# A four-layer graph network on one core: epsilon inside the layernorm statistics, masks on ScalarE, the label table as bf16 parts, and a new order of all engines

## The chip, the cores and the metric

One Trainium2 chip, one of its NeuronCores. The metric is the device time of one launch in microseconds. Engines are called PE (TensorE), PEld (its weight loads), DVE (VectorE), ACT (ScalarE), POOL (GpSimd) and SP (the engine that issues most DMAs).

## The reference, cut to what matters

`x` is (64, 128, 256) fp32: 64 graphs of 128 nodes. `adj` is (64, 128, 128) int32 with values 0 and 1. Four blocks follow one another, each `x = x + block(relu(layernorm(x)), adj)`.

```python
# block 0, three layers l; mask0 = adj > 0 or diagonal
scores = leaky(si[:, :, None] + sj[:, None, :] + attn_b[l])       # masked with -inf
h = layernorm(x + softmax(scores) @ x, g1[l], beta1[l])
x = layernorm(h + gelu(h @ W1[l] + b1[l]) @ W2[l] + b2[l], g2[l], beta2[l])
# block 1: one head, mask adj == 0 -> -1e9, out = elu(attention @ Wh)
# block 2: 8 heads of 32, mask -> -1e30, out = relu(att @ xh)
# block 3
out = feature + einsum('bni,doi->bno', feature, weights)
out = out + take(bias, graph, axis=0).sum(axis=2)                  # bias is (16, 256)
```

`layernorm` is `(x - mean) * rsqrt(var + 1e-5)`. In block 3 `graph` is `adj`, so each node needs, for each of 16 labels, how often it stands in its row; those counts times `bias` are added.

## The kernel before, in words

**Tiling.** Block 0 works on segments of two graphs. A graph's 128 nodes lie on the partitions. There are 96 segments: 64 graphs by 3 layers in pairs. Segments go through in groups of 12 (4 pairs of graphs, layer by layer); one group is one iteration, eight in all. The first and the last iteration are written out, the six between are a hardware loop (`eng.Fori`, L520). Blocks 1 to 3 work on 4 graphs at a time; this is called a tail here. There are 16 tails, two to an iteration. The first 15 use `work[0]`, the last uses `work[1]`, whose buffers lie in those of block 0.

**The order.** Each engine runs its instructions in program order. `schedule()` makes that order: it walks slots (one per segment) and, in each slot, the numbers h from 0 to T - 1 = 399. Every step has a number in the table at the head of the file; a step of the main part (`M_...`) with number h + 400 j belongs to a segment j slots ahead, a step of the tail with number h + 400 k belongs to phase k of the tail (six phases, so a tail lasts six slots). Numbers order the steps of one engine only; between engines semaphores do it. Slots of an iteration are called here by their tail phase: phases 0 to 5 of the first tail, then 0 to 5 of the second. A slot is counted from one `M_SCORES` matmul on PE to the next.

**What stands in a slot.** PE: `FF1_AT` (four blocks of 12 matmuls, L1435), `FF2_AT` (four of 8, L1454, the first with 8 more from L1459) and `FF2_LOW_AT` (four of 4, L1469), `M_SCORES` (L1293, L1296), `M_ET` and `M_HT` (transposes, L1288), `M_AGG` (L1303). fp32r operands are split into a high and a low part; that is why FF1 is three products. ACT: `GELU_AT` (L929), `GH_AT` (L941), `M_T` (L820), `M_EXP` (L826), copies out of PSUM (L831, L838). POOL: `GL_AT` (L774), `M_HTL` (L751), the inverse square roots `M_..._RS` and `N_RS` (L725 adds epsilon to the variance, L727 raises to -0.5), `M_X1` (L738), the masks (L715 and L718 for block 0, L762 for a tail). DVE: `M_N2` (statistics, L958 to L964), `M_XN` (L985), `M_XB` (L994), `M_HTH` (L1049), `M_RECIP` (L1032), `M_HP` (L1037 and statistics), `M_HN` (L970), `M_MAX` (L1027). For a new pair of graphs (four slots of twelve, those of phases 5, 0, 1 and 2) DVE has also `M_LN0` (statistics of x) and `M_Z0` (normalise, Relu, four dot products, L970 to L1020), and POOL a mask and `M_X1`.

**The steps that the change touches or the prediction names.**

- `rsqrt` (POOL, L722): two instructions with a semaphore wait between them. `mask0` (L709) and `tail` at h = 0 (L753): int32 adjacency to a bf16 mask of 0 or -1e30, added to scores by PE with `identb` (L1293) and by DVE (L1127, `G2_SUM`).
- Tail phases 0 and 1: `COUNT_AT`, `TREE_AT` (DVE, L1064 to L1077) count labels; `N_AT`, `N_Z` normalise; `G1_...` is block 1. `N_AT[0]` waits for `M_X1` of POOL (L738), which waits for `M_XB`.
- Phase 2: `G2_V` (PE, L1375), `G2_V_COPY` (ACT L891, then DVE L1118 and L1119), `G2_BT` (PE, L1380), then the scores' row vector goes out to HBM and comes back spread over partitions (SP).
- Phases 3 to 5: four rounds g, two buffers of `u`: `G2_SUM`, `G2_LEAKY`, `G2_MAX` (DVE, L1127, L1135, L1141), `G2_EXP` (ACT, L899), `G2_ET` (PE transposes, L1288), `G2_ET_COPY` (ACT, L905), `G2_AGG` (PE, L1392), `G2_AGG_COPY` (ACT, L908). `G2_ET[g]` waits for `G2_EXP[g]` and for `G2_AGG_COPY[g-1]`.
- Phase 5: `G2_BACK` (PE), `G2_X3` (DVE), `G3_CNT` (PE, L1407: four transposes of the counts), `G3_CNT_COPY` (ACT, L914), `N_ZT[2]` (PE), `G3_OUT` (PE, L1416 and L1417: per graph two fp32 products with `Wg3` and one with `table`).

```python
for k in range(KC):
    pe.matmul(o, w.qT[:, k, g * P:(g + 1) * P], Wg3[:, k, :], start=(k == 0), stop=False)
i = pe.matmul(o, w.cntT[:, g * P:(g + 1) * P], table[:, :], start=False, stop=True)
```

## Time and profile before

| | |
|---|---|
| median of 3 runs | 2177.06 us (2172.4 to 2178.13) |
| the profiled execution's own time | 2174.12 us |
| its span, first to last instruction | 2172.4 us |
| mean granted TensorE clock | 0.954 |
| busy share PE / PEld / DVE / ACT / POOL | 90% / 82% / 76% / 71% / 49% |
| one iteration in the middle (714.92 to 970.14) | 255.2 us |

The span is 1.7 us under the execution's own time. A busy share is an average over slots with different limits, so the slots are read one by one. In a row of the timeline the first number is the start, the second the time to the end of the last instruction of the group; matmuls overlap, so what a group costs PE is the distance to the start of the next group. A note in brackets is the idle time of the engine before the row and what ended it.

### The profile page before, as it was taken

The numbers are of one execution on the slowest core, as the hardware profiler recorded it, in microseconds if no ns is written. First come the engines' busy times: TensorE is split into PE (matmuls) and PEld (weight loads), VectorE is DVE, ScalarE is ACT, GpSimd is POOL, SyncE is SP. The second block draws the span as 40 slices with busy tenths as digits, with TensorE's granted clock in tenths as the row PEclk, the third lists the DMA queues.
The fourth block names the chain that finished last, engine by engine and source line by source line (L and its number), as shares of the span: only waits on it lengthen the run. The fifth ranks groups of instructions, "written<-read, shape, count | busy, mean of one in ns | idle before, by whom it ended". The sixth has DMA issues, their size and how long they took to land.

```text
span 2172.4 us, 44933 instructions
## 1 busy us (share of the span) xinstructions
PE 1959.6 (90%) x14885; PEld 1792.2 (82%) x14885; DVE 1643.6 (76%) x5344; ACT 1543.3 (71%) x4018; POOL 1056.8 (49%) x1229
## 2 busy tenths in 40 slices
...
DMA packets 69437, 79.98 MB, mean 37 GB/s; under 512 B 4348, under 2 KB 59716, under 8 KB 69188
## 3 DMA queue, kind: packets, MB, share of 16 engines
...
q14 instruction: 119, 0.97, 0.1%
...
## 4 chain that ended last, share of the span: by engine, by line
PE 42%; ACT 26%; DVE 17%; issue 7%; POOL 4%; DMA 1%; ACTq 0%; POOLq 0%; DVEq 0%
PE ps L1435 13%; ACT u L899 7%; PE ps L1454 7%; PE ps L1288 5%; PE ps L1416 3%; PE ps L1469 3%; ACT gf L929 3%; DVE u L1064 3%; ACT L929 3%; ACT z L905 3%; PE ps L1303 2%; PE ps L1375 2%; PE ps L1417 2%; POOL gl L774 2%; ACT gh L941 2%
## 5 line engine op out<-in xcount | busy, mean ns | idle before, releaser
L774 POOL TENSOR_TENSOR gl<-gf,gh 128x512 fp32r<-128x512 f32 x384 | 521.3, 1360 | 536.8 <-ACT gh L941 533.9
L929 ACT ACTIVATE gf<-ps,cols 128x256 f32<-128x256 f32 x768 | 311.8, 482 | 80.0 <-PE ps L1435 78.7
L1435 PE MATMUL ps<-hTh,W1h 128*128 128x256 f32 x1536 | 337.2, 302 | 16.8 <-issue 12.7
L1435 PE MATMUL ps<-hTh,W1l 128*128 128x256 f32 x1536 | 317.6, 289 | 0.0
L1435 PE MATMUL ps<-hTl,W1h 128*128 128x256 f32 x1536 | 317.3, 289 | 0.0
L1454 PE MATMUL ps<-W2h,gh 128*128 128x258 f32 x1536 | 271.8, 300 | 3.3 <-ACT gh L941 1.8
L1435 PEld LDWEIGHTS ps<-hTh,W1h 128*128 128x128 f32 x1536 | 245.2, 197 | 22.9 <-issue 17.3
L1469 PE MATMUL ps<-W2h,gl 128*128 128x258 f32 x1536 | 253.5, 296 | 4.6 <-POOL gl L774 4.6
L1454 PE MATMUL ps<-W2l,gh 128*128 128x258 f32 x1536 | 248.0, 284 | 0.0
L1435 PEld LDWEIGHTS ps<-hTh,W1l 128*128 128x128 f32 x1536 | 245.9, 196 | 0.0
L1435 PEld LDWEIGHTS ps<-hTl,W1h 128*128 128x128 f32 x1536 | 245.5, 196 | 0.2 <-POOL hTl L751 0.2
L941 ACT ACTIVATE gh<-gf 128x512 fp32r<-128x512 f32 x384 | 230.5, 632 | 8.1 <-issue 7.9
L1454 PEld LDWEIGHTS ps<-W2h,gh 128*128 128x128 f32 x1536 | 217.6, 192 | 19.1 <-DVE wx L985 7.8
L727 POOL TENSOR_TENSOR rstd<-ve,mhalf 128x2 f32<-128x2 f32 (+1 forms) x269 | 210.5, 782 | 21.1
L1469 PEld LDWEIGHTS ps<-W2h,gl 128*128 128x128 f32 x1536 | 209.2, 192 | 9.6 <-POOL gl L774 5.1
L1454 PEld LDWEIGHTS ps<-W2l,gh 128*128 128x128 f32 x1536 | 212.7, 191 | 0.0
L751 POOL TENSOR_TENSOR hTl<-hT,hTh 128x512 fp32r<-128x512 f32 x96 | 123.0, 1281 | 163.1 <-DVE hTh L1049 163.1
L899 ACT ACTIVATE u<-u,nmxT 128x128 f32<-128x128 f32 x480 | 185.6, 393 | 1.6 <-DVE nmxT L1141 1.4
L849 ACT ACTIVATE qT<-ps 128x512 f32<-128x512 f32 x90 | 49.1, 596 | 172.9 <-PE ps L1288 172.9
L1127 DVE SCALAR_TENSOR_TENSOR u<-u,srcT,neg 128x128 f32<-128x128 f32 x480 | 154.6, 392 | 14.9 <-DMA u<-target_rows 14.7
L1025 DVE COPY idleV<-idleV 128x1 f32<-128x1 f32 x96 | 14.3, 149 | 197.8 <-ACT tE L820 197.5
L929 ACT ACT_TABLE_LOAD x110 | 141.1, 1283 | 12.4 <-DVE cols L1254 10.4
...
## 6 DMA issues: line engine op xcount, KB each, us to landing
...
```

What stands on the lines that cost most here:

```text
L727: pool.tensor_tensor(rstd[i][:, :], ve[i][:, :], mhalf[:, 0:ng[i]], ALU.pow).then_inc(out_ready.sem, 1)
L751: pool.tensor_tensor(hTl[c.s % 2][:, :, :], hT[c.s][:, :, :], hTh[c.s % 2][:, :, :].bitcast(F32), ALU.subtract).then_inc(hTl_ready.sem, 1)
L774: pool.tensor_tensor(gl[:, (FP * o + p) % NS, :], gf[:, (FP * o + p) % NG, :], gh[:, (FP * o + p) % NS, :].bitcast(F32), ALU.subtract).the ...
L899: i = act.activation(w.u[:, g % 2, hd, :], w.u[:, g % 2, hd, :], ACT.Exp, bias=w.nmxT[:, g % 2, hd:hd + 1], accum_out=w.ssumT[:, g, hd:hd ...
L905: act.activation(w.z[:, c * C:(c + 1) * C], ps[:, w.bank + c, :], ACT.Copy).then_inc(w.eT2_ready.sem, 1)
L929: i = act.activation(gf[:, (FP * o + p) % NG, c * CM:(c + 1) * CM], ps[:, FF1 + p % 2, c * CM:(c + 1) * CM], ACT.Gelu, bias=b1T[:, l, 2 * ...
L941: act.activation(gh[:, (FP * o + p) % NS, :], gf[:, (FP * o + p) % NG, :], ACT.Copy).then_inc(gh_ready.sem, 1)
L1127: i = dve.scalar_tensor_tensor(w.u[:, g % 2, hd, :], w.u[:, g % 2, hd, :], w.srcT[:, g, hd:hd + 1], w.neg1[:, g, :], ALU.add, ALU.add)
L1288: ins = pe.transpose(ps[:, bank, i * P:(i + 1) * P], src(i), identf)
L1435: ins = pe.matmul(ps[:, FF1 + p % 2, c % 2 * CM:(c % 2 + 1) * CM], w[:, l, k, c * P:(c + 1) * P], v[s % 2][:, k, :], start=(i == 0 and k = ...
L1454: pe.matmul(y[g], gh[:, r, m:m + P], w[:, l, c, :], start=(w is W2h and c == 0), stop=False, skip_group_check=True)
L1469: ins = pe.matmul(ps[:, FF2 + g, 0:DX], gl[:, r, m:m + P], W2h[:, l, c, :], start=False, stop=(c == FC - 1), skip_group_check=True)
```

## The change

1. **Epsilon.** Each statistics tile gets nine numbers a row in place of six. The third triple is (0, 0, D x 1e-5), set once; the aggregation then yields variance plus epsilon, and POOL's addition (L725) and its semaphore are gone: 272 instructions.
2. **Masks.** ACT forms `Relu(-1e30 * adj + 1e30)` in place of POOL (32 of 256 elements, 16 of 512). The mask has the other sign, so PE multiplies with `minusb` (-1 on the diagonal) and DVE subtracts. POOL keeps the product with `offdiag`, and loses 48 carrier instructions.
3. **Label table.** The table is loaded three times, at partitions 0, 32 and 64, and made in place into three bf16 parts that sum to it. ACT repeats the counts five times as bf16 (`cntR`, 320 elements), PE transposes them by bf16 matmuls with `identb`, and one bf16 matmul with 80 rows replaces the fp32 one with 16.
4. **Order.** Almost every number of the table at the head of the file is another.

```diff
-N_AT = (268, 744, 2191)
+N_AT = (275, 805, 2250)
...
-G2_EXP = (1511, 1761, 1905, 2010)
+G2_EXP = (1492, 1726, 1961, 2060)
...
+        minusb = sb("minusb", [P, P], BF16)
+        amount = sb("amount", [P, 1])
+        TK = 64 + NLAB
+        table = sb("table", [TK, D])
+        tableb = sb("tableb", [TK, D], BF16)
...
-        st6 = [sb(f"st6{i}", [P, ng[i], 6])[:, :, :] for i in range(4)]
+        st6 = [sb(f"st6{i}", [P, ng[i], 9])[:, :, :] for i in range(4)]
...
-                small.append((table[0:NLAB, :], L3_bias))
+                for t in range(3):
+                    small.append((table[32 * t:32 * t + NLAB, :], L3_bias))
...
                 pool.wait_ge(*mv_ready(seg, k))
-                pool.tensor_tensor(ve[i][:, :], mv[i][:, :, 1], epsG[:, 0:ng[i]], ALU.add).then_inc(ve_ready.sem, 1)
-                pool.wait_ge(*ve_ready(seg, k))
-                pool.tensor_tensor(rstd[i][:, :], ve[i][:, :], mhalf[:, 0:ng[i]], ALU.pow).then_inc(out_ready.sem, 1)
+                pool.tensor_tensor(rstd[i][:, :], mv[i][:, :, 1], mhalf[:, 0:ng[i]], ALU.pow).then_inc(out_ready.sem, 1)
...
+                    act.activation(neg0[c.s][:, :, :], adjM[:, :, :], ACT.Relu, scale=MASKED,
+                                   bias=amount[:, 0:1]).then_inc(neg_part.sem, 1)
...
+                    act.activation(w.neg1[:, :, :], w.adjT[:, :, :], ACT.Relu, scale=MASKED,
+                                   bias=amount[:, 0:1]).then_inc(w.neg1_ready.sem, 1)
...
+                if h == G3_CNT:
+                    act.wait_ge(*w.cnt_ready(q, 2))
+                    act.activation(w.cntR.rearrange("p g (a v) -> p g a v", v=NLAB),
...
-                    act.activation(w.cntT, ps[0:NLAB, w.bank, :], ACT.Copy).then_inc(w.cntT_ready.sem, 1)
+                    act.activation(w.cntT, ps[0:TK, w.bank, :], ACT.Copy).then_inc(w.cntT_ready.sem, 1)
...
+            def eps_triple(i):
+                dve.memset(st6[i][:, :, 6:8], 0.0)
+                dve.memset(st6[i][:, :, 8:9], D * EPS)
...
-                        i = pe.transpose(ps[0:NLAB, w.bank, g * P:(g + 1) * P], w.cnt[:, g, :], identf)
+                        i = pe.matmul(ps[0:TK, w.bank, g * P:(g + 1) * P], w.cntR[:, g, :], identb[:, :], start=True, stop=True)
...
-                    i = pe.matmul(o, w.cntT[:, g * P:(g + 1) * P], table[:, :], start=False, stop=True)
+                    i = pe.matmul(o, w.cntT[:, g * P:(g + 1) * P], tableb[:, :], start=False, stop=True)
```

Where instructions move, in the order of the built programs. Line numbers of the change are 16 higher on DVE and 4 to 9 higher on ACT.

**DVE, phase 0 of the first tail**, from `M_N2` (`st<-ps`) to `M_HP` (`wh<-ps`); `st<-xt` is `N_AT[0]`, `wx<-wx` is `M_XB`, and L970 with L1020 (L986 with L1036) are the ends of `M_Z0`. Before:

```order
L958 BN_STATS st<-ps 128x6 x2
...
L985 SCALAR_TENSOR_TENSOR wx<-ps,mv,gamma 128x258 x2
L970 TENSOR_SCALAR xc<-xc,mv,rstd 128x2x128 x2
...
L1020 TENSOR_SCALAR xc<-xc,attb 128x2
L994 SCALAR_TENSOR_TENSOR wx<-wx,rstd,betab 128x258 x2
L1048 REGISTER_ALU
L1049 CAST hTh<-hT 128x512
L1081 REGISTER_ALU
L958 BN_STATS st<-xt 128x6 x4
...
L1037 SCALAR_TENSOR_TENSOR wh<-ps,rsum,xc 128x256 x2
```

And in the change:

```order
L986 TENSOR_SCALAR xc<-xc,mv,rstd 128x2x128 x2
...
L1036 TENSOR_SCALAR xc<-xc,attb 128x2
L1074 REGISTER_ALU
L1080 TENSOR_SCALAR u<-adjT 128x512 x8
L995 REGISTER_ALU
L974 BN_STATS st<-ps 128x6 x2
...
L1001 SCALAR_TENSOR_TENSOR wx<-ps,mv,gamma 128x258 x2
L1048 RECIPROCAL rsum<-ssum 128x2
L1010 SCALAR_TENSOR_TENSOR wx<-wx,rstd,betab 128x258 x2
...
L974 BN_STATS st<-xt 128x6 x4
...
L1053 SCALAR_TENSOR_TENSOR wh<-ps,rsum,xc 128x256 x2
```

`M_Z0` has moved from between `M_XN` and `M_XB` to ahead of `M_N2`, in front of the label comparisons; `N_AT[0]` still stands ahead of `M_HP`.

**DVE, phase 2**, the end of `M_Z0`, `M_XB` and the four `G2_V_COPY` (`srcT`). Before:

```order
L1119 TENSOR_TENSOR srcT<-ps,batt 128x8
L970 TENSOR_SCALAR xc<-xc,mv,rstd 128x2x128 x2
...
L1020 TENSOR_SCALAR xc<-xc,attb 128x2
L994 SCALAR_TENSOR_TENSOR wx<-wx,rstd,betab 128x258 x2
L1118 COPY dstT<-ps 128x8
L1119 TENSOR_TENSOR srcT<-ps,batt 128x8
```

And in the change:

```order
L1036 TENSOR_SCALAR xc<-xc,attb 128x2
L974 BN_STATS st<-ps 128x6 x2
...
L1001 SCALAR_TENSOR_TENSOR wx<-ps,mv,gamma 128x258 x2
L1136 COPY dstT<-ps 128x8
L1137 TENSOR_TENSOR srcT<-ps,batt 128x8
L1048 RECIPROCAL rsum<-ssum 128x2
L1010 SCALAR_TENSOR_TENSOR wx<-wx,rstd,betab 128x258 x2
L1065 CAST hTh<-hT 128x512
L1136 COPY dstT<-ps 128x8
```

The first-layer stretch no longer stands between the second and the third of the copies for which `G2_BT` waits.

**ACT, phase 5**, from the copies of round 2 on; `z<-ps` is `G2_ET_COPY`, `u,ssumT` is `G2_EXP`, `qT<-ps` is `G2_AGG_COPY`, `gf` is `GELU_AT`. Before (the first row is the copy of round 2):

```order
L905 ACTIVATE z<-ps 128x512 x2
L941 ACTIVATE gh<-gf 128x512
L899 ACT_TABLE_LOAD
L899 ACTIVATE u,ssumT<-u,nmxT 128x128 x8
L908 ACTIVATE qT<-ps 128x2x128
L941 ACTIVATE gh<-gf 128x512
L820 ACTIVATE tE<-ps,xc 128x128 x2
L905 ACTIVATE z<-ps 128x512 x2
L929 ACT_TABLE_LOAD
L929 ACTIVATE gf<-ps,cols 128x256 x2
L908 ACTIVATE qT<-ps 128x2x128
```

And in the change:

```order
L909 ACTIVATE z<-ps 128x512 x2
L903 ACTIVATE u,ssumT<-u,nmxT 128x128 x8
L912 ACTIVATE qT<-ps 128x2x128
L938 ACT_TABLE_LOAD
L938 ACTIVATE gf<-ps,cols 128x256 x2
L909 ACTIVATE z<-ps 128x512 x2
L950 ACTIVATE gh<-gf 128x512
L938 ACTIVATE gf<-ps,cols 128x256 x2
L912 ACTIVATE qT<-ps 128x2x128
```

The copy of round 3 (the second `z<-ps`) now stands behind a table load and a GELU pair. On PE, `G2_ET[2]` has moved from the end of phase 4 to behind the two FF1 blocks of phase 5.

## Rows read from the trace of the kernel before

**Rows 1.** The page, part 1: busy us, share of the span, instructions.
```profile
PE 1959.6 (90%) x14885; PEld 1792.2 (82%) x14885; DVE 1643.6 (76%) x5344; ACT 1543.3 (71%) x4018; POOL 1056.8 (49%) x1229
```
**Rows 2.** Windows: us; PE, PEld, DVE, ACT, POOL busy; PEclk, DMA, GB/s.
```profile
714.92:733.68 18.76, 14.70 (x120) 14.39 (x120) 15.82 (x58) 10.29 (x22) 15.49 (x21) 0.95 0.27 78
733.68:760.03 26.35, 24.96 (x165) 23.30 (x165) 22.99 (x78) 16.43 (x42) 12.71 (x16) 0.90 0.02 6
760.03:786.96 26.93, 22.68 (x146) 21.09 (x145) 18.43 (x74) 16.09 (x37) 17.88 (x21) 0.87 0.09 22
802.32:820.82 18.50, 17.96 (x170) 16.82 (x168) 16.23 (x44) 18.44 (x61) 8.63 (x10) 1.00 0.20 72
820.82:849.74 28.92, 26.68 (x205) 21.93 (x203) 17.18 (x48) 22.29 (x56) 12.30 (x14) 1.00 0.00 1
849.74:864.18 14.44, 14.44 (x120) 14.29 (x119) 12.28 (x42) 10.29 (x22) 9.11 (x10) 1.00 0.24 73
```
**Rows 3.** Waits of PE: us in total, times, longest us.
```profile
PE ps L1288 <- ACT qT L908: 46.9, 45, 3.8
PE ps L1293 <- DVE wh L1037: 34.8, 11, 4.1
PE ps L1380 <- DVE srcT L1119: 14.9, 8, 2.0
```
**Rows 4.** Timeline of PE, phase 5: counts, output products, a bf16 matmul.
```profile
835.03 0.60 PE L1407 MATMUL ps<-resI,cnt 128*16 128x128 f32 x4
...
844.06 0.69 PE L1417 MATMUL ps<-table,u 16*128 16x256 f32 x2
844.68 1.13 PE L1416 MATMUL ps<-Wg,qT 128*128 128x256 f32 x4
...
849.74 0.28 PE L1293 MATMUL ps<-neg,identb 128*128 128x256 bf16 x1
849.86 0.61 PE L1296 MATMUL ps<-resI,xc 128*128 128x128 f32 x4
```
**Rows 5.** Timeline of PE behind the loop's jump: the same step twice.
```profile
763.57 0.63 PE L1435 MATMUL ps<-hTh,W1l 128*128 128x256 f32 x2
...
766.83 0.40 PE L1435 MATMUL ps<-hTh,W1l 128*128 128x256 f32 x2
```
**Rows 6.** Timeline of DVE, phase 0: `M_N2`, `M_Z0` from 724.98 to `M_XB`, `N_AT[0]`.
```profile
723.05 0.75 DVE L958 BATCH_NORM_STATS2 st<-ps 128x6 f32<-128x256 f32 x2
...
724.98 1.03 DVE L970 TENSOR_SCALAR xc<-xc,mv,rstd 128x256 f32<-128x256 f32 x2
...
728.27 0.88 DVE L994 SCALAR_TENSOR_TENSOR wx<-wx,rstd,betab 128x258 f32<-128x258 f32 x2
...
730.70 1.41 DVE L958 BATCH_NORM_STATS2 st<-xt 128x6 f32<-128x256 f32 x4 [1.21 <-POOL xt L738]
```
**Rows 7.** Timeline of ACT, phase 5: two copies, a table load, a GELU pair.
```profile
821.83 1.10 ACT L905 ACTIVATE z<-ps 128x512 f32<-128x512 f32 x2
...
823.46 1.28 ACT L899 ACT_TABLE_LOAD   x1
...
831.52 0.84 ACT L929 ACTIVATE gf<-ps,cols 128x256 f32<-128x256 f32 x2
```
**Rows 8.** Groups by form: busy us, mean ns; idle before.
```profile
L1417 PE MATMUL ps<-table,xc 16*128 16x256 f32 x8 | 4.9, 710 | 0.0
L762 POOL TENSOR_SCALAR neg<-wh 128x512 bf16<-128x512 int32 x1 | 1.9, 1927 | 0.1
L725 POOL TENSOR_TENSOR ve<-mv,epsG 128x2 f32<-128x2 f32 x224 | 59.3, 265 | 132.9 <-DVE mv L964 132.9
L727 POOL TENSOR_TENSOR rstd<-ve,mhalf 128x4 f32<-128x4 f32 x45 | 45.4, 1008 | 3.5
L1135 DVE SCALAR_TENSOR_TENSOR u<-u 128x1024 f32<-128x1024 f32 x60 | 78.8, 1314 | 0.5
L1135 DVE SCALAR_TENSOR_TENSOR xc<-xc 128x1024 f32<-128x1024 f32 x4 | 4.9, 1226 | 0.1
```

More of the change, by code:

```diff
@@ L30 @@
 MASKED = -1e30
-FF1_AT = (0, 17, 227, 245)
-GELU_AT = (105, 132, 328, 374)
-GH_AT = (172, 192, 383, 437)
-GL_AT = (198, 240, 304, 493)
-FF2_AT = (313, 329, 454, 541)
-FF2_LOW_AT = (322, 507, 527, 583)
-M_N2, M_N2_RS, M_XN, M_XB, M_X1 = 139, 201, 193, 258, 212
-M_LN0, M_LN0_RS, M_Z0, M_MASK = 44, 145, 252, 167
-M_SCORES, M_T, M_MAX, M_EXP = 372, 464, 363, 538
-M_ET, M_ET_COPY, M_RECIP = 632, 646, 669
-M_AGG, M_HP, M_N1_RS, M_HN = 695, 673, 721, 855
-M_HT, M_HT_COPY, M_HTH, M_HTL = 1041, 1056, 1067, 1017
@@ L57 @@
-COUNT_AT = (20, 133, 429, 441)
-TREE_AT = (356, 445)
-N_AT = (268, 744, 2191)
-N_RS = (284, 937, 2210)
-N_Z = (319, 766, 2249)
-N_ZT = (423, 1039, 2323)
-N_ZT_COPY = (428, 971, 2379)
-G1_V = (499, 517, 529, 576)
-G1_V_COPY = (515, 536, 548, 554)
-G1_SCORES, G1_T, G1_MAX, G1_EXP = 582, 626, 496, 630
-G1_ET, G1_ET_COPY, G1_RECIP, G1_AGG, G1_ELU_EXP, G1_ELU = 653, 651, 631, 707, 677, 738
-G2_V = (1057, 1059, 1071, 1089)
-G2_V_COPY = (974, 1023, 1061, 1066)
-G2_BT, G2_BT_COPY = 1109, 1075
-G2_SUM = (1253, 1450, 1581, 1901)
@@ L73 @@
-G2_LEAKY = (1306, 1474, 1785, 1925)
-G2_MAX = (1342, 1510, 1854, 1951)
-G2_EXP = (1511, 1761, 1905, 2010)
-G2_ET = (1531, 1842, 1952, 2140)
-G2_ET_COPY = (1593, 1799, 1975, 2086)
-G2_AGG = (1650, 1906, 2009, 2181)
-G2_AGG_COPY = (1769, 1908, 2019, 2124)
-G2_BACK, G2_X3 = 2200, 2184
-G3_CNT, G3_CNT_COPY, G3_RES = 2229, 2180, 2312
-G3_OUT = (2341, 2343, 2350, 2365)
-G3_SUM = (2317, 2373)
+FF1_AT = (80, 89, 222, 231)
+GELU_AT = (71, 96, 312, 342)
+GH_AT = (88, 176, 376, 417)
+GL_AT = (174, 337, 380, 403)
@@ new lines @@
+FF2_AT = (303, 328, 536, 557)
+FF2_LOW_AT = (385, 535, 577, 580)
+M_N2, M_N2_RS, M_XN, M_XB, M_X1 = 160, 125, 202, 257, 196
+M_LN0, M_LN0_RS, M_Z0, M_MASK, M_DIAG = 4, 98, 55, 168, 179
+M_SCORES, M_T, M_MAX, M_EXP = 394, 424, 406, 571
+M_ET, M_ET_COPY, M_RECIP = 625, 654, 646
+M_AGG, M_HP, M_N1_RS, M_HN = 676, 704, 870, 838
+M_HT, M_HT_COPY, M_HTH, M_HTL = 995, 1044, 1067, 1119
+COUNT_AT = (64, 159, 416, 436)
+TREE_AT = (391, 439)
+N_AT = (275, 805, 2250)
+N_RS = (365, 846, 2188)
+N_Z = (329, 848, 2256)
```

121 lines of the change are left out of this document (78 added, 43 removed).

## The prediction

> **What bounds the kernel now.** I read the page's shares first. PE is busy for 90% of the span, DVE for 76% and ACT for 71% [rows 1], so PE is the first candidate and its work and its gaps are what can be won. An average hides the slots, so the windows come next [rows 2]. They are cut at each `M_SCORES`; the rows are phases 0, 1, 2, 4 and 5 of the first tail and phase 0 of the second. A slot without tail work on PE takes 14.44 us, all of it PE (849.74 to 864.18). Three things stand out against it. The slot of phase 0 of the first tail has the same PE work, 14.70 us, and lasts 18.76. Phases 1 and 2 of that tail last 26.35 and 26.93 us, with granted clocks of 0.90 and 0.87. Phase 5 lasts 28.92 us with 2.2 us of PE idle, and in phase 4 ACT is busy 18.44 of 18.50 us. The pattern repeats in all six iterations of the loop at about 255 us each, and nearly so in the one written out behind it.
>
> The list of waits names the gaps [rows 3]: `M_SCORES` on `M_HP` of DVE (34.8 us in 11 times, up to 4.1 each), `G2_BT` on `srcT` of DVE (14.9 us in 8), and transposes on `G2_AGG_COPY` of ACT (46.9 us in 45). The first two belong to the slots of new graphs, where DVE is nearly full (22.99 of 26.35 us in phase 1 [rows 2]). A gap costs more than itself: behind the loop's jump the FF1 pairs run at the lower of TensorE's two levels (1.2 instead of 2.4 GHz) and a group that takes 0.40 us takes 0.63 [rows 5]. The timelines then give the order inside the slots [rows 4, 6, 7].
>
> **The table's product.** In phase 5 the fp32 product of counts and table costs PE 0.62 us a graph (844.06 to 844.68), and it stands in an unbroken stream of PE work [rows 4]. One bf16 matmul of 256 columns in the same stream costs 0.12 us (849.74 to 849.86). That is the nearest row; bounds are 0.12 and 0.31, half of the fp32 pair. I take 0.12: 0.50 us a graph, 2.0 us a tail. The four count transposes take 0.60 us [rows 4]; four bf16 matmuls of 128 columns take 0.3 at most, if a half of a 256-column one and its weight load lie behind each other. So 2.3 us of PE a tail, two tails an iteration: 4.6 us. The repeat of the counts and the copy of 80 rows instead of 16 are ACT's, about 0.5 us each by the copies of 512 elements (1.10 us for two [rows 7]); they sit under FF1 and AGG of phase 5, where ACT is idle for 6.6 of 28.92 us. Gone cover would cost 0.5 us a tail.
>
> **Epsilon.** 272 additions of 265 ns leave POOL [rows 8]. The aggregation reads nine numbers a row for six, which I cost at nothing (bounds 0 and 0.05 us a row, some 3 us on DVE over the whole run, mostly in slots where DVE idles). On POOL's side the saving lies beside PE work everywhere but in the last tail, where three normalisations stand on the chain: 0.8 us.
>
> **Masks.** ACT takes 0.4 to 0.6 us for each of 48; in phases 0 and 1 it is idle for 8.5 and 9.9 us [rows 2], so nothing in the loop. In front of the last tail POOL's mask of 1927 ns [rows 8] is followed by a low part for which PE waits; there 1.9 us goes. In the first iteration the three loads of the table and its five small DVE steps lie under weight preparation: nothing, at most 3 us.
>
> **DVE in phase 0.** Now `M_N2` starts 8.1 us into the slot (723.05), `M_Z0` takes 724.98 to 728.27, and after `M_XB` and `M_HTH` DVE waits 1.21 us for `M_X1` of POOL before `N_AT[0]` at 730.70; `M_HP` follows, and `M_SCORES` stood idle for it 4.1 us [rows 2, 3, 6]. The change puts `M_Z0` ahead of `M_N2`. From `M_N2` to `M_HP` 3.3 us fall away; ahead of it 3.0 us are added, of which about 1.5 fill time in which DVE waited (it idles 18.76 - 15.82 = 2.9 us in this slot, 1.2 of it for POOL). Net 1.8 us earlier; PE's wait shrinks from 4.1 to 2.3. `N_AT[0]` with its wait for POOL still stands ahead of `M_HP`, so the wait does not go. I leave the clock loss of phase 1 (0.10 of 26.35 us) as it is.
>
> **DVE in phase 1.** `M_Z0` moves ahead of `G1_MAX`, for which ACT's exponentials and then PE's `G1_ET` wait: 3.0 us later. `M_LN0` moves into the wait for `M_T`, and `M_T` comes 1.4 us sooner since `N_ZT[0]` stands behind one FF1 block, not two. I take these as even: 0, with bounds of 2 us either way.
>
> **DVE in phase 2.** The stretch no longer stands ahead of the last `G2_V_COPY`. The wait of `G2_BT`, 2.0 us in each iteration [rows 3], goes, and with it one of the two spells at the lower clock in this slot; 0.13 of 26.93 us is 3.5 us lost to the clock, half of it 1.75. The gap behind the jump (rows 5 start at it) and its spell stay. Together 3.75 us.
>
> **ACT and PE in phases 4 and 5.** This is where the new order costs. Round 3's copy `z` now stands behind a table load (1.28 us [rows 7]) and a GELU pair (0.84 us [rows 7]). From `G2_AGG_COPY[2]` on PE has `G2_ET[3]` and two low blocks, 16 matmuls that I take at the 0.12 us of rows 4, 1.9 us, and then waits for a copy that starts at 2.1 us and takes 1.1: 1.3 us new (3.2 less 1.9). `G2_BACK` waits 0.2 us less. `N_Z[2]` has lost `M_XN` as cover for the 1.0 us of POOL's power [rows 8], and `N_ZT[2]` comes some 1.3 us earlier in PE's stream (`M_HT` and `FF2_LOW[0]`, eight matmuls, no longer stand ahead, and the counts are shorter), of which the 0.3 us of the epsilon addition and the slack there take part: 0.7 us new, between 0 and 1.3. Sum 1.7 to 1.8 us a tail, taken as 1.7, 3.4 an iteration. `G2_ET[2]` only changes slot.
>
> **The sum.** An iteration: -4.6 - 1.8 - 3.75 + 3.4 = -6.75 us. Seven iterations have these slots: -47.3. The last two tails have no such cover: 2.3 us for the one, and for the very last 3.9 (its table products are 4.9 us [rows 8], at the lower clock, and become 1.0), with 0.8 and 1.9 from above, -9 in all. Total -56.3 us. The profiled execution took 2174.1 us, so 2117.8; the median of the runs shown, 2177.06, lies 2.9 us above it, and I forecast **2121 us**.
>
> **A rule weighed.** The same DVE operation on two SBUF operands takes 1314 ns on average and 1226 ns in the last tail, where POOL is nearly idle [rows 8]: 7% that goes with POOL's activity. The Trainium skill (SBUF — State Buffer, Who interferes with whom) says that a DVE instruction with two SBUF inputs and a GpSimd instruction that reads SBUF lock each other out of one shared port. By that rule the masks and additions that leave POOL would shorten DVE where it is full; the trace agrees with its sign. What the rows give: 7% of DVE's 57 us in phases 0 to 2, cut by a seventh as POOL's work is, 0.6 us an iteration, 4 us in all, and the sum would be -60. I keep -56, as not all of that DVE work has two operands in SBUF.
>
> **Rivals.**
> *DVE is off the path in the new slots.* If `M_HP` comes in time in phase 0, the remaining 2.3 us go, and the clock spell of phase 1 (2.6 us): 4.9 us x 7 = 34 more, **2087 us**. For it: the slot holds 15.8 us of DVE work against 14.7 of PE, only 1.1 over. Against: `M_X1` and `N_AT[0]` are still ahead.
> *The order gives nothing.* Only the table and the end count: -4.6 x 7 - 9 = -41, **2136 us**; with phase 1 losing its 2 us as well, 2150.
> *ACT becomes the bound in the rounds.* Phases 4 and 5 keep ACT busy for 40.7 of 47.4 us, and it now stands before `z` of round 2 until PE has done two FF1 blocks. If `G2_ET[3]`, `G2_AGG[3]` and `G2_BACK` each wait for a load and GELU pair (2.1 us), a tail loses 6.3 us instead of 1.7: 4.6 x 14 = 64 us more, **2185 us**, slower than before. It decides from 4.0 us more a tail (56 / 14). Against: ACT has no more table loads than before in these two phases, and the waits there now are 0.5 to 1.2 us each.
> *The bf16 product is no cheaper than half.* At 0.31 us a graph it saves 0.19 less, 0.8 us a tail: 2133 us; the change would do its work at a smaller size.
>
> **How the numbers follow.** The forecast has 0.45 with the cheaper-by-less case in it, DVE off the path 0.22, the order giving nothing 0.18, no change 0.05, ACT the bound 0.10. What a measurement of this kernel can tell from no change is 0.3%, 6.5 us. Faster 0.85, same 0.05, slower 0.10. The range goes from 2085 (the first rival) to 2160 (the second with 10 us for the unknown costs of phases 1 and 5); outside lie the slower case, no change, and a little below.
>
> **What would show it.** In the profile after: L1417's successor a single bf16 matmul with 0.12 us to its neighbour, phase 5 near 28.3 us, `M_SCORES` of phase 0 idle for 2 to 3 us, no idle ahead of `G2_BT`, new idle ahead of `G2_AGG[3]`, an iteration of some 248 us. An iteration over 253 us, or PE idle of more than 5 us in phase 5, would make it wrong.

## The result

The change brings the kernel from 2177.6 to **2110.3 us** (median of 4 runs each, 2107.6 to 2116.4 for the change), a ratio of 0.9696 [0.9675, 0.9716]. The profiled execution took 2110.2 us, 63.9 less than that of the kernel before; its span is 2108.5 us at a mean granted clock of 0.969.

Part 1 of the page of the change:

```profile
PE 1898.5 (90%) x14821; PEld 1767.1 (84%) x14821; DVE 1661.1 (79%) x5361; ACT 1575.2 (75%) x4082; POOL 910.2 (43%) x863
```

Against [rows 1] PE has 61 us less to do, POOL 147 us; ACT has 32 and DVE 17 us more. Windows of the first five of the six slots in [rows 2], same columns:

```profile
697.91:715.62 17.71, 14.77 (x121) 14.32 (x120) 15.63 (x58) 11.34 (x24) 10.39 (x12) 1.00 0.27 83
715.62:743.23 27.61, 25.63 (x165) 23.84 (x166) 24.90 (x83) 16.84 (x43) 11.31 (x12) 0.88 0.02 6
743.23:766.22 22.99, 21.09 (x147) 19.55 (x146) 16.48 (x70) 15.57 (x37) 11.54 (x12) 0.93 0.03 10
781.92:799.97 18.05, 17.23 (x162) 16.08 (x160) 16.45 (x45) 17.93 (x50) 9.77 (x8) 1.00 0.22 72
799.97:827.58 27.61, 24.56 (x209) 22.10 (x208) 18.72 (x52) 23.04 (x67) 11.39 (x10) 1.00 0.01 2
```

The iteration in the middle lasts 248.7 us (697.91 to 946.60) instead of 255.2. Phases 0, 2 and 5 are shorter, phase 1 is not. Phases 1 and 2 vary from one iteration to the next with the clock behind a gap (25.9 to 27.6 and 22.5 to 25.4 us), so the table uses means over seven iterations. "Start" ends where the iterations behind the first begin (an `M_SCORES` of phase 0), "end" follows the last `M_SCORES`.

| us | start | seven iterations | end | phase 0 | 1 | 2 | 3 | 5 | 7 | 8 | 11 |
|---|---|---|---|---|---|---|---|---|---|---|---|
| before | 204.3 | 1755.8 | 212.2 | 19.2 | 26.0 | 26.3 | 15.4 | 28.9 | 23.3 | 20.0 | 28.9 |
| change | 200.1 | 1713.0 | 195.4 | 17.9 | 26.7 | 23.7 | 15.7 | 27.6 | 23.1 | 20.1 | 27.6 |

(Phases 6 to 11 here are phases 0 to 5 of the second tail. The 19.2 us of phase 0 before are 18.8 in six iterations and 21.9 in the first; in the change it is 17.7 in six and 19.0 in the first.) Up to the first `M_SCORES` the profiles of the kernels below differ by 3 us (12.9 to 16.3 us), and up to the end of the start by 6 us (200.0 to 205.7), without a pattern, so the -4.2 is not shown to be an effect.

The granted clock rose with the change, from 0.954 to 0.969 over the span. Taking each slot's length times the part by which its granted clock is below 1, phases 0 to 2 lost 5.6 us an iteration to the lower clock before and lose 3.2 in the change, an estimate from the granted clock of each slot.

Waits of PE in the change, as [rows 3]:

```profile
PE ps L1317 <- ACT qT L912: 27.8, 31, 3.2
PE ps L1322 <- DVE wh L1053: 24.6, 10, 3.0
...
PE ps L1421 <- ACT z L909: 16.2, 17, 1.0
PE ps L1317 <- DVE wh L986: 15.5, 8, 2.6
PE ps L1317 <- ACT u L872: 14.3, 7, 2.4
```

`M_SCORES` waits 10 us less in all, and `G2_BT` waits only in the last tail. Other waits are new or have grown: `G2_AGG` for the copies of `G2_ET_COPY` (16.2 us, before 2.1), the transposes `M_HT` for `M_HN` (15.5 us, before 1.8; 11.7 of it in phase 2, up to 2.5 us at a time, where the wait of `G2_BT` had been), and the transposes of block 1 for `G1_EXP` (14.3 us, before 7.4). The timeline of PE, phase 5:

```profile
811.91 0.64 PE L1421 MATMUL ps<-z,V 128*32 128x128 f32 x16 [1.01 <-ACT z L909]
...
813.43 1.09 PE L1317 MATMUL ps<-resI,qT 128*128 128x128 f32 x8 [0.29 <-ACT qT L912]
...
817.60 0.39 PE L1436 MATMUL ps<-identb,cntR 128*80 128x128 bf16 x4
817.83 1.08 PE L1332 MATMUL ps<-xc,lE 128*128 128x256 f32 x4
...
821.25 1.09 PE L1317 MATMUL ps<-resI,z 128*128 128x128 f32 x8 [0.49 <-DVE z L986]
...
824.05 0.27 PE L1446 MATMUL ps<-tableb,u 80*128 80x256 bf16 x1
824.16 1.03 PE L1445 MATMUL ps<-Wg,qT 128*128 128x256 f32 x4
825.03 0.27 PE L1446 MATMUL ps<-tableb,u 80*128 80x256 bf16 x1
```

The table product costs 0.11 us (824.05 to 824.16), and the gap ahead of `G2_AGG[3]` is there, 1.01 us where 1.3 was forecast.

### The profile page after: what moved, and what is told of

Its sections match the earlier page's. It is cut to its first block, busy times and chain, and to the rows that moved or that the text cites. A ratio compares the mean times of both kernels' runs of the same rounds, so it can differ in the third digit from the quotient of the medians.

```text
span 2108.5 us, 44544 instructions
## 1 busy us (share of the span) xinstructions
PE 1898.5 (90%) x14821; PEld 1767.1 (84%) x14821; DVE 1661.1 (79%) x5361; ACT 1575.2 (75%) x4082; POOL 910.2 (43%) x863
## 4 chain that ended last, share of the span: by engine, by line
issue 34%; POOL 20%; DVE 17%; PE 14%; ACT 13%; POOLq 0%; DVEq 0%; ACTq 0%
POOL gl L761 12%; POOL rstd L722 5%; PE ps L1464 4%; ACT u L903 4%; PE ps L1317 2%; DVE st L974 2%; PE ps L1483 2%; ACT gf L938 2%; DVE u L1080 2%; DVE z L986 2%; DVE u L1090 2%; ACT z L909 1%; POOL xt L733 1%; ACT L938 1%; PE ps L1498 1%
## 5 line engine op out<-in xcount | busy, mean ns | idle before, releaser
L722 POOL TENSOR_TENSOR rstd<-mv,mhalf 128x2 f32<-128x2 f32 (+1 forms) x269 | 208.3, 781 | 696.7 <-DVE mv L980 696.7
L1464 PEld LDWEIGHTS ps<-hTh,W1h 128*128 128x128 f32 x1536 | 240.6, 194 | 13.7 <-issue 9.8
L1498 PE MATMUL ps<-W2h,gl 128*128 128x258 f32 x1536 | 242.0, 290 | 0.1
L845 ACT ACTIVATE qT<-ps 128x512 f32<-128x512 f32 x90 | 49.5, 596 | 154.1 <-PE ps L1317 154.1
L986 DVE TENSOR_SCALAR wh<-wh,mv,rstd 128x256 f32<-128x256 f32 x192 | 71.0, 412 | 103.7 <-POOL rstd L722 103.7
L1145 DVE SCALAR_TENSOR_TENSOR u<-u,srcT,neg 128x128 f32<-128x128 f32 x480 | 138.8, 360 | 0.8 <-DMA u<-target_rows 0.8
```

What stands on the lines that cost most here:

```text
L722: pool.tensor_tensor(rstd[i][:, :], mv[i][:, :, 1], mhalf[:, 0:ng[i]], ALU.pow).then_inc(out_ready.sem, 1)
L845: act.activation(w.qT[:, c, :], ps[:, w.bank + c, :], ACT.Relu).then_inc(w.q_T.sem, 1)
L986: ins = dve.tensor_scalar(dst(g), src(g), mv[i][:, g, 0:1], rstd[i][:, g:g + 1], ALU.subtract, ALU.mult)
L1145: i = dve.scalar_tensor_tensor(w.u[:, g % 2, hd, :], w.u[:, g % 2, hd, :], w.srcT[:, g, hd:hd + 1], w.neg1[:, g, :], ALU.add, ALU.subtract)
L1464: ins = pe.matmul(ps[:, FF1 + p % 2, c % 2 * CM:(c % 2 + 1) * CM], w[:, l, k, c * P:(c + 1) * P], v[s % 2][:, k, :], start=(i == 0 and k = ...
L1498: ins = pe.matmul(ps[:, FF2 + g, 0:DX], gl[:, r, m:m + P], W2h[:, l, c, :], start=False, stop=(c == FC - 1), skip_group_check=True)
```

## The experiments

All ratios are to the kernel before on the same chip. "Against the change" takes the medians, 2110.3 for the change. The runs were made on several chips, on which the kernel before has medians from 2174.7 to 2180.1 us, so these differences are good to some 5 us; where that matters, go by the ratios (0.9696 for the change).

| run | median us | ratio | against the change |
|---|---|---|---|
| operations alone | 2126.4 | 0.9781 [0.9760, 0.9802] | +16 |
| order alone | 2224.7 | 1.0227 [1.0206, 1.0248] | +114 |
| table back | 2150.1 | 0.9886 [0.9870, 0.9903] | +40 |
| epsilon back | 2132.6 | 0.9814 [0.9793, 0.9834] | +22 |
| masks back | 2148.6 | 0.9874 [0.9855, 0.9894] | +38 |
| `M_Z0` back | 2151.7 | 0.9898 [0.9874, 0.9922] | +41 |
| copy of round 3 first | 2114.3 | 0.9716 [0.9695, 0.9738] | +4 |
| `N_AT[0]` behind `M_HP` | 2126.1 | 0.9774 [0.9757, 0.9792] | +16 |
| and `N_ZT[0]` later | 2127.1 | 0.9756 [0.9740, 0.9772] | +17 |
| `G1_MAX` first | 2113.1 | 0.9699 [0.9674, 0.9725] | +3 |
| low part behind `M_X1` | 2158.4 | 0.9905 [0.9888, 0.9921] | +48 |
| low part ahead of the root | 2150.8 | 0.9891 [0.9872, 0.9910] | +40 |

### Operations alone

```diff
-FF1_AT = (80, 89, 222, 231)
+FF1_AT = (0, 17, 227, 245)
...
-G1_MASK = 287
+G1_MASK, G3_REP = 0, 2179
```

> The operations of the change (epsilon triple, masks on ScalarE, bf16 label table) with the order of before; only the repeat of the counts gets a number of its own, just ahead of the copy of the counts. Theory (the sum of the prediction): 2.3 us a tail in the loop and 9 us at the end, about -41 us against the kernel before, 2133 to 2139 us. Rival, a share of the gain is from elsewhere (start and end parts that the sum put at 0 and -9): if the first 204 us shrink by about 4 us and the last 212 us by 12 or more here, the unpredicted parts belong to the operations, and the run comes out near 2125. Rival, the masks on ScalarE cost in the old order: ScalarE's 0.5 us lands ahead of exponentials in phases 0 and 1, and the run stays above 2145.

2126.4 us, -49. The iterations lose 30.6 us, the end 20.9. So the end is the operations' doing, as the rival said, and more than it said. Of the 30.6, 19 lie in phases 5 and 11, where the table works, and 10 in phases 0 to 2, where the granted clock rose as in the change (3.4 us lost to it an iteration). But this kernel isn't the operations at their best: the repeat of the counts stands too late on ACT, and PE waits for it:

```profile
PE ps L1436 <- ACT cntR L918: 22.5, 14, 1.9
```

Phases 5 and 11 last 27.1 and 27.8 us here, where 28.9 less the 2.84 us that the table is worth (below) would be 26.1 and 26.0. Over the iterations that is some 18 us, an estimate from these slots.

### Order alone

The kernel before with the change's table of numbers.

> The kernel before with the new table of numbers alone; POOL keeps its masks, at their new numbers. Theory (the sum of the prediction): -2.15 us an iteration, about -15 us, 2159 to 2164 us; the slot of phase 0 about 17 us, no idle of TensorE ahead of the row-vector matmul of phase 2, and new idle ahead of the aggregation of round 3. Rival: the order gives nothing by itself, 2174 to 2180, and what it won after the change came from masks and epsilon additions that left POOL. Rival for the end: if the last 212 us shrink by 5 us or more here, the unpredicted part of the end belongs to the order.

2224.7 us: **49.5 slower**, neither theory nor rival. On average phase 0 lasts 21.3 us, phase 5 30.7, phase 11 31.5. Its timeline of PE, phase 0:

```profile
742.46 0.74 PE L1455 MATMUL ps<-W2h,gh 128*128 128x258 f32 x4 [1.60 <-DVE wx L986]
...
750.27 0.27 PE L1294 MATMUL ps<-neg,identb 128*128 128x256 bf16 x1 [3.30 <-DVE wh L1038]
```

The wait ahead of `M_SCORES` is 0.4 us longer than in the change (3.30 for 2.94); what is new is the one ahead of FF2 for `M_XN` (14.2 us in all, 2.0 in the change). "Masks back" below shows where it comes from.

With the old operations the new order costs 49 us; with the new ones the kernel is 16 us faster (2126.4 to 2110.3), and the late repeat alone may account for all of these 16. So the two parts can't be added, and no run here shows that the order as a whole gives anything. The next three runs undo one operation each inside the new order.

### Table back

```diff
-i = pe.matmul(ps[0:TK, ...], w.cntR[:, g, :], identb[:, :], start=True, stop=True)
+i = pe.transpose(ps[0:NLAB, ...], w.cnt[:, g, :], identf)
...
-i = pe.matmul(o, w.cntT[:, ...], tableb[:, :], start=False, stop=True)
+i = pe.matmul(o, w.cntT[:, ...], table[:, :], start=False, stop=True)
```

> The changed kernel with the fp32 label table and the fp32 transposes of the counts as before. Theory: 2.3 us a tail for fourteen tails in the loop and about 6 us in the last two, +38 us, 2146 to 2151 us, with phase 5 near 29.9 us instead of 27.6. Rival, part of the product was under a wait already: +20 us, 2130, since the new idle of TensorE ahead of the aggregation of round 3 is after the transposes of the counts and would not change, but the wait for z in front of the layernorm transposes (0.5 us) would shrink.

+40 us, phase 5 30.4 us: the theory in sum, but not in its shares. The iterations hold 26.4 of it (32 was said) and the end 12 (6 was said). Phases 5 and 11 are 2.84 and 2.83 us longer, but phase 0 is 0.7 us shorter (16.9 us in six of seven iterations, 17.7 in the change) and phase 2 0.8, where the granted clock differs too. PE time that the table gives back in phase 5 is in part waited away ahead of `M_SCORES` (24.6 us in all in the change, 21.3 here), and an iteration keeps 3.8 us of 5.7. Timeline of PE, phase 5:

```profile
831.53 0.69 PE L1423 MATMUL ps<-table,u 16*128 16x256 f32 x2
832.16 1.13 PE L1422 MATMUL ps<-Wg,qT 128*128 128x256 f32 x4
833.22 0.69 PE L1423 MATMUL ps<-table,u 16*128 16x256 f32 x2
```

A graph takes 1.69 us (831.53 to 833.22); in the change it takes 0.98 (824.05 to 825.03). So the fp32 table product costs 0.63, and the fp32 product behind it 1.06 where it costs 0.87 behind a bf16 one: 0.71 a graph, not 0.50, and the whole 2.84 a tail. The count transposes gave nothing: from the last FF1 group ahead of them to FF2 it is 1.34 us in the change and 1.35 here. The gaps ahead of `G2_AGG[3]` and `N_ZT[2]` are the same 1.0 and 0.5 us as in the change.

### Epsilon back

```diff
+pool.tensor_tensor(ve[i][:, :], mv[i][:, :, 1], epsG[:, 0:ng[i]], ALU.add).then_inc(ve_ready.sem, 1)
+pool.wait_ge(*ve_ready(seg, k))
-pool.tensor_tensor(rstd[i][:, :], mv[i][:, :, 1], mhalf[:, 0:ng[i]], ALU.pow).then_inc(out_ready.sem, 1)
+pool.tensor_tensor(rstd[i][:, :], ve[i][:, :], mhalf[:, 0:ng[i]], ALU.pow).then_inc(out_ready.sem, 1)
```

> The changed kernel with POOL's addition of epsilon and its semaphore back (six-number statistics). Theory: beside TensorE's work in the loop and 0.8 us at the end, at most 4 us more, 2110 to 2114 us. Rival, the normalisation chains are what TensorE waits for in several slots (0.3 us more for each of the transposes of phase 5, 7 and 11 and for the slot of new graphs): 0.3 us times 3 to 4 an iteration, and 3 to 5 us in the last tail, +12 us, 2122.

+22 us. Against the change phases 0, 1, 3, 5, 7, 8, 9 and 11 are 0.2 to 0.8 us longer, phase 2 1 us shorter, 16 us over the iterations; the end is 4.4 longer. The rival was right, and too small: the waits that grew are those for normalised tensors and what hangs on them, in most slots of this order (`z` 27.6 us in all for 18.8, `M_XN` 4.2 for 2.0, `M_SCORES` 26.7 for 24.6).

### Masks back

```diff
-if h == M_DIAG and c.new:
+if h == M_MASK and c.new:
...
+pool.tensor_scalar(neg0[c.s][:, :, :], adjM[:, :, :], 0, -MASKED, ALU.is_le, ALU.mult)
```

and the tail's mask likewise at h = 0.

> The changed kernel with both masks formed by GpSimd again (with the new sign), the block 0 mask at its new number and the tail's at the start of a tail's first slot. Theory (what the runs so far leave): the order alone cost +49 us, and table and epsilon back in the new order cost 40 and 22 us; if the costs add, the masks are worth 2225 - 2110 - 40 - 22 = 52 us in the new order, 2162 us, most of it in the slot of phase 0 (about 20 us instead of 17.7), where GpSimd then forms two masks ahead of what VectorE waits for. Rival (the prediction's own term): masks are hidden in the loop and worth 1.9 us at the end, 2112 us; then epsilon, table and masks are worth more together than one by one.

+38 us: phase 0 lasts 21.1 instead of 17.9 us (22 us in seven iterations), the end 9 more. Timeline of POOL, phase 0:

```profile
711.44 1.93 POOL L763 TENSOR_SCALAR neg<-adjT 128x512 bf16<-128x512 int32 x1
...
714.69 1.53 POOL L728 TENSOR_TENSOR rstd<-mv,mhalf 128x2 f32<-128x2 f32 x2
...
724.11 1.07 POOL L718 TENSOR_SCALAR neg<-adjM 128x256 bf16<-128x256 int32 x1
```

DVE and PE:

```profile
715.45 0.74 DVE L983 TENSOR_SCALAR wh<-wh,mv,rstd 128x256 f32<-128x256 f32 x2 [2.63 <-POOL rstd L728]
...
728.60 1.41 DVE L971 BATCH_NORM_STATS2 st<-xt 128x6 f32<-128x256 f32 x4 [3.07 <-POOL xt L739]
```

```profile
724.07 0.75 PE L1480 MATMUL ps<-W2h,gh 128*128 128x258 f32 x4 [2.08 <-DVE wx L998]
```

By these rows it is mainly the tail's mask that costs, though no run puts back one mask alone. It stands on POOL ahead of the two roots for which `M_HN` and `M_Z0` wait; DVE waits 2.63 us there (0.36 in the change), all that follows on it is late, and TensorE waits ahead of FF2 for `M_XN`: 16.9 us in all, 2.0 in the change. The mask of block 0 stands between the next root and `M_X1`, and DVE waits 3.07 us for `M_X1` (1.21 in the change), but behind that `M_SCORES` waits only 2 us more in all (26.8 for 24.6). In the order alone the same tail mask (729.38, 1.93 us) stands ahead of the same roots. The three operations come to +100 us one by one, and +114 together: within the new order they nearly add. What doesn't add is operations and order: in the new order `M_Z0` stands ahead of `M_N2` on DVE, so what delays POOL's root for it delays all that follows there.

### `M_Z0` back

```diff
-M_LN0, M_LN0_RS, M_Z0 = 4, 98, 55
+M_LN0, M_LN0_RS, M_Z0 = 4, 98, 252
```

> The changed kernel with the normalisation of a new pair of graphs (M_Z0) at its old number, between the two halves of the second layernorm. Theory (the sum of the prediction): the 1.8 us of phase 0 and the 3.75 us of phase 2 come back, +5.5 us an iteration, +39 us, 2149 us; the slot of phase 0 near 19.5 us. Rival: with masks and epsilon off GpSimd the stretch fits at either place, and phase 1 gains 2 us (the transposes of block 1 no longer wait for it): +10 us or less, 2120.

+41 us, the theory's number, and its two places with it: phase 0 +0.9 (1.8 was said), phase 2 +4.4 (3.75). Phase 1 gains 2.1 us and phase 11 loses 2.0, where TensorE now waits for the tail's last normalisation; neither was in the sum. That makes 32 us in the iterations, and the end is 4.5 longer, so the 41 for 39 is in part luck. Its timeline of PE shows both waits of the kernel before again:

```profile
731.34 0.37 PE L1322 MATMUL ps<-neg,minusb 128*128 128x256 bf16 x1 [3.83 <-DVE wh L1053]
...
780.13 0.28 PE L1409 MATMUL ps<-resI,dstT 128*32 128x128 f32 x1 [2.43 <-DVE srcT L1137]
```

The rival's 2 us in phase 1 are there too; it was the rest that it left out.

### The copy of round 3 first

```diff
-G2_ET_COPY = (1667, 1877, 2051, 2079)
+G2_ET_COPY = (1667, 1877, 2051, 2070)
-G2_AGG_COPY = (1772, 1967, 2069, 2114)
+G2_AGG_COPY = (1772, 1967, 2069, 2095)
```

> The changed kernel with ScalarE's copy of round 3 ahead of the table load and the GELU pair, and the copy of the aggregation of round 3 ahead of the second GELU pair. Theory: the idle of TensorE ahead of the aggregation of round 3 (1.01 us) and ahead of the transposes behind it (0.29) goes, 1.3 us a tail, -18 us, 2092 us. Rival: ScalarE is what is full there; it would then stand idle about 1.1 us for the transposes of round 3, all that follows on it comes that much later, and TensorE waits instead for the exponentials, the GELU or the transposes of the tail's layernorm: 0 to +10 us, 2110 to 2120.

+4 us, not distinguishable from the change, as the rival said. ACT, phase 5:

```profile
810.93 1.08 ACT L909 ACTIVATE z<-ps 128x512 f32<-128x512 f32 x2 [0.81 <-PE ps L1317]
812.04 1.28 ACT L938 ACT_TABLE_LOAD   x1
```

and PE, the transposes behind round 3:

```profile
815.16 1.09 PE L1317 MATMUL ps<-resI,qT 128*128 128x128 f32 x8 [1.70 <-ACT qT L912]
```

The 1.01 us are gone, 1.41 are new one step later and 0.41 behind that; phases 5 and 11 are 0.8 us longer each. ACT waits for the transposes and does the load afterwards, where the change does the load meanwhile.

### `N_AT[0]` behind `M_HP`, and `N_ZT[0]` later too

```diff
-N_AT = (275, 805, 2250)
+N_AT = (305, 805, 2250)
```

> The changed kernel with the statistics of the tail's first layernorm (N_AT of phase 0) behind the attention's output step (M_HP) instead of ahead of it. Theory: TensorE's idle of 2.94 us ahead of the scores of phase 0 goes, and with it the stretch at the low clock behind it (about 1.5 us): -3 to -4.5 us an iteration, -21 to -32 us, 2078 to 2089. Rival: VectorE itself is full there (16 us of work in a slot that would last 14.7), so the wait moves to the transposes of the tail's first layernorm, and no more than 1 us an iteration is won: 2103 or above.

+16 us. Windows of phases 0 and 1:

```profile
702.51:717.12 14.61, 14.61 (x122) 14.23 (x121) 13.78 (x49) 11.32 (x24) 7.29 (x9) 1.00 0.33 97
717.12:746.40 29.28, 25.41 (x166) 23.64 (x165) 27.07 (x90) 16.96 (x43) 14.35 (x15) 0.88 0.03 8
```

PE, phase 1:

```profile
723.40 1.97 PE L1317 MATMUL ps<-resI,z 128*128 128x128 f32 x8 [3.53 <-DVE z L986]
```

Phase 0 has no idle left, and it is all in phase 1. On average phase 0 gains 3.1 us, phases 1 and 2 lose 2.6 and 0.6, and phase 7, which has the same `N_AT` without a new pair, loses 2.2 with nothing won ahead of it: the 16 us. The second run takes `N_ZT` from 481 to 490, behind both FF1 blocks:

> As the run before (the tail's first statistics behind the attention's output step), and on TensorE the transposes of the tail's first layernorm stand behind both FF1 blocks of phases 1 and 7 instead of between them. Theory: what the last run won in phase 0 (2.94 us) it lost ahead of these transposes (3.53 us in phase 1, 2.1 in phase 7), since VectorE normalises later; with a block of FF1 more (2.9 us at the lower clock, 1.5 at full) as cover, phase 1 is back near 26.5 and phase 7 near 23.5 us, and the sum is 3 us an iteration under the change: 2085 to 2095 us. Rival: VectorE is full in phases 0 and 1 together, the wait moves on to the first product of block 1 or to the scores of block 1, and the run stays above 2105.

+17 us by the medians, +13 by the ratios, the rival: phase 1 stays at 29.4 us, phase 7 gains 0.6. In the windows of the first run above DVE is busy for 40.9 of 43.9 us; moving the place where TensorE waits does not shorten that.

### `G1_MAX` first

```diff
-G1_T, G1_MAX, G1_EXP = 548, 620, 495, 647
+G1_T, G1_MAX, G1_EXP = 548, 620, 454, 647
```

> The changed kernel with the maximum of block 1 ahead of the new pair's normalisation on VectorE in phase 1. Theory: the idle of TensorE ahead of the transposes of block 1 (1.98 us in each of seven iterations, for ScalarE's exponentials, which wait for this maximum) goes: -10 to -14 us, 2097 to 2101 us. Rival: VectorE then stands idle 1.2 us for the transposed scores, and what follows (the second layernorm's halves, the output step) is late by as much: the scores of phase 2 wait instead, 2107 to 2113.

+3 us (2108.1 to 2117.5), the same as the change: the rival's number, at another place than it named. Phase 1 gains 1.8 us and phase 2 loses 1.7: the wait at block 1's transposes is gone, and the one behind the loop's jump, in phase 2, grew from 1.90 to 2.94 us:

```profile
745.93 0.63 PE L1464 MATMUL ps<-hTh,W1h 128*128 128x256 f32 x2 [2.94 <-ACT gf L938]
```

### GpSimd's low part behind `M_X1`, and ahead of the root

In phase 0 of the change DVE's `M_XB` takes 2.12 us where it took 0.88 [rows 6]. DVE and POOL in that stretch:

```profile
709.16 2.12 DVE L1010 SCALAR_TENSOR_TENSOR wx<-wx,rstd,betab 128x258 f32<-128x258 f32 x2
...
712.82 1.41 DVE L974 BATCH_NORM_STATS2 st<-xt 128x6 f32<-128x256 f32 x4 [1.21 <-POOL xt L733]
```

```profile
708.88 1.30 POOL L761 TENSOR_TENSOR gl<-gf,gh 128x512 fp32r<-128x512 f32 x1
710.14 0.85 POOL L715 TENSOR_TENSOR neg<-neg,offdiag 128x256 bf16<-128x256 bf16 x1
```

```diff
-GL_AT = (174, 337, 380, 403)
+GL_AT = (198, 337, 380, 403)
...
-M_DIAG = 179
+M_DIAG = 197
```

> The changed kernel with GpSimd's first low part of GELU and its mask product behind the addition M_X1 instead of ahead of it. In the trace of the change the second half of the second layernorm on VectorE (two operations on two SBUF operands) takes 2.12 us in phase 0 where it took 0.88 before, exactly while GpSimd forms that low part and the mask product. Theory: the two lock each other out of SBUF; without them beside it the pair takes 0.88 to 0.95 us again in phases 0 and 1, M_X1 and the statistics behind it start 1.2 us sooner, TensorE's idle ahead of the scores of phase 0 falls from 2.9 to 1.7 us: -1.2 to -2.5 us an iteration, 2093 to 2102 us. Rival: the 2.12 us come from a wait of VectorE for the inverse root; they stay, and the low part that is now later costs a wait of the low FF2 products: 2110 to 2120.

The mechanism is shown, the gain isn't. By form, with the low part behind:

```profile
L1010 DVE SCALAR_TENSOR_TENSOR wx<-wx,rstd,betab 128x258 f32<-128x258 f32 x64 | 28.0, 481 | 0.4
```

481 ns each, where the change has 709 (42.8 us). Phase 0 falls to 16.3 us and phase 2 to 22.5, but the run is 48 us slower, above both theory and rival, since phase 11 grew from 27.6 to 34.4 us. There `M_XB` comes late in both kernels; POOL waits for it with `M_X1`, and here the low part stands behind that, which holds ACT's next GELU:

```profile
957.51 0.84 ACT L938 ACTIVATE gf<-ps,cols 128x256 f32<-128x256 f32 x2 [4.79 <-POOL gl L761]
```

The last run puts both ahead of the root, `GL_AT[0]` at 122 and `M_DIAG` at 124, where POOL stands idle for 4 to 10 us:

> The changed kernel with GpSimd's first low part of GELU and its mask product ahead of the inverse root of the second layernorm (where GpSimd stands idle for 4 to 10 us in every slot) instead of behind it. Theory (SBUF shared by VectorE and GpSimd): the pair of operations of the second layernorm's second half takes 0.88 us in every slot, as in the run before, M_X1 comes 1.2 us sooner in phase 0, and nothing comes later; phase 0 near 16.3 us and phase 2 near 22.5 as in the run before, without its losses in phases 3, 5 and 11: -10 to -20 us, 2090 to 2100 us. Rival: the phases' losses of the run before came from something else than the late low part (the clock, or the output step on VectorE), or the low part that is now ahead delays the inverse root where its input comes late (phases 5 and 11, 1.5 us): no gain, 2106 or above.

+40 us. `M_XB` takes 479 ns everywhere, no engine waits longer for POOL than in the change, and now other operations of DVE pay. The rival has the number, but neither of its reasons. DVE, phases 0 and 1:

```profile
712.44 1.84 DVE L986 TENSOR_SCALAR xc<-xc,mv,rstd 128x256 f32<-128x256 f32 x2
...
734.41 4.37 DVE L1080 TENSOR_SCALAR u<-adjT 128x512 bf16<-128x512 int32 x8
```

POOL beside them:

```profile
712.84 1.29 POOL L761 TENSOR_TENSOR gl<-gf,gh 128x512 fp32r<-128x512 f32 x1 [0.44 <-ACT gh L950]
...
735.49 1.50 POOL L761 TENSOR_TENSOR gl<-gf,gh 128x512 fp32r<-128x512 f32 x1 [0.28 <-ACT gh L950]
```

The same two take 0.74 and 2.77 us in the change. The first keeps phase 0 where it was (17.9 us). Phases 3, 8 and 9 are 0.9 to 1.0 us longer each, with TensorE ahead of FF2 or of `M_HT`. In phase 1 the counting is on the way to block 1, and TensorE waits 4.0 us there:

```profile
748.11 1.11 PE L1317 MATMUL ps<-resI,u 128*128 128x128 f32 x4 [4.04 <-ACT u L872]
```

## Where the prediction was right and where it was wrong

It said 2121 us and why; 2110.3 is 10.7 below, inside its range. Between the two profiled executions the forecast had -56.3 us and -63.9 came. The seven iterations gave 42.8 for 47.3, 6.1 us each for 6.75; the end gave 16.8 for 9, and the start, for which nothing was said, 4.2. So the number is near because the loop's shortfall and the end's surplus work against each other. By its steps:

- **Table, 2.3 us a tail: mis-sized.** The run without it gives 2.84 (phase 5: 30.44 against 27.60). The product alone was right at 0.11 to 0.12; that the fp32 product behind it would be 0.19 us shorter was not seen. The 0.3 us of the count transposes did not come: their 0.60 us is the length of a row, and to the next group it is 0.44 (824.83 to 825.27 in that run). Phases 5 and 11 get 5.7 us for 4.6, but 1.5 of it is lost again in phases 0 and 2, and an iteration keeps 3.8. The half-price rival is refuted.
- **`M_Z0` moved, phases 0 and 2, 5.55 us: the places right, the sizes not.** Undone, it costs 41 us against the 39 that this term stands for, with terms in it that were not in the sum. TensorE's wait in phase 0 is 2.94 us (2 to 3 was said), and none is left ahead of `G2_BT` in the loop. Measured on the change itself, phase 0 gained 1.3 of the 1.8 and phase 2 2.6 of the 3.75, since a wait ahead of `M_HT` came up there (1.7 us an iteration); phase 1 lost 0.7, inside its bounds. The clock gave more than the 1.75 us that was said, 2.4 us over phases 0 to 2 by the sum in the section on the result, and the operations alone gave nearly all of it (2.2). That sum is not steady, though: "copy of round 3 first", which differs from the change in two places on ACT only, loses 1.2 us to the clock where the change loses 3.2.
- **Copy of round 3, +1.7 us a tail: the mechanism right, the sum nearly.** The gap is 1.01 for 1.3, ahead of `N_ZT[2]` 0.49 for 0.7; phases 4 and 5 of the windows together changed by -1.76 us, and with 2.84 from the table that leaves +1.1 for the rest. The gap ahead of `G2_BACK` shrank by 0.7 us, not 0.2. That the order could be mended by the copy's place is refuted.
- **Phases 3 and 6 to 9, left out of the sum,** together cost 0.5 us an iteration more than before.
- **The end, -9 us: this step failed.** It is -16.8. The very last products were priced as the table's own time:

```profile
2155.60 2.04 PE L1416 MATMUL ps<-Wg,hT 128*128 128x256 f32 x4 [0.78 <-ACT hT L849]
...
2158.72 2.08 PE L1416 MATMUL ps<-Wg,hT 128*128 128x256 f32 x4
```

That is the kernel before: a graph takes 3.12 us (2155.60 to 2158.72), and all four take as long, at the lower clock. The same stretch of the change:

```profile
2098.66 2.05 PE L1445 MATMUL ps<-Wg,hT 128*128 128x256 f32 x4 [0.78 <-ACT hT L845]
2100.50 0.42 PE L1446 MATMUL ps<-tableb,xc 80*128 80x256 bf16 x1
2100.71 1.56 PE L1445 MATMUL ps<-Wg,hT 128*128 128x256 f32 x4
...
2102.22 1.03 PE L1445 MATMUL ps<-Wg,hT 128*128 128x256 f32 x4
```

From the first product to the end of the span it is 9.8 us for 16.8: 7.0 saved where 3.9 was said, since the fp32 products shrink too and the clock rises in the second graph. The remaining 9.8 us stand for 5.0 said: 1.3 in phase 11, 2.5 in the products of the last tail but one, and most of the rest between the two, where the last slots drain and the last two tails run side by side. Undone one by one, the masks cost the end 9.0 us (1.9 was said) and epsilon 4.4 (0.8); 1.5 of either is the clock, which rose only in the last graph there.
- **Epsilon and masks beside other work in the loop, 0: failed as a statement about the new kernel.** They cost it 16 and 28 us of its iterations when put back. In the old order no run separates them: all operations together gave 31 us over the iterations, 10 of it in phases 0 to 2, where the table does nothing and the clock rose. The prediction costed each edit in the order it left; in the order it entered, POOL's roots stand ahead of `M_Z0` and so of the whole of phase 0. ACT's masks take 0.53 us (32 of them) and 0.71 (16) where 0.4 to 0.6 was said. The third triple itself costs 7 ns an aggregation, 166 for 159, 4.7 us of DVE in all (up to 3 was said).
- **The rivals.** "DVE off the path" did not come, and moving `N_AT[0]` shows why: the idle returns in phase 1. "The order gives nothing" is not refuted: with the new operations the order is worth 16 us where 15 was forecast, but some 18 us of waiting for the late repeat of the counts stand in that comparison, and with the old operations it is +49. A run of the operations alone with the repeat placed earlier would tell; there is none. ACT did not become the bound.
- **The port rule.** DVE as a whole gained nothing from POOL's lighter load: it is busy 17 us longer. By groups it gained and lost: counting is 16.5 us shorter, `G2_SUM` 15.9 and the normalisations with `wh` 12.4; `G2_LEAKY` is 17.9 us longer, `M_XB` 26.4, and a negation of 128x4 in block 1 12.4. The rule names the pairs; which of them meet is the order's doing, and the 4 us that were worked out from POOL's load alone did not come.

No kernel tried here beats the change.
